# Attention scores as 128-row matmuls on two half-zeroed copies of Q, and router logits with the high tokens loaded once for eight columns, in an eight-core early-fusion transformer block

## The chip, the cores and the metric

The kernel runs on the 8 cores of one Trainium2 chip. Each core takes 4 of the 32 images and does the whole block for them; the cores exchange nothing. The metric is the device time of the slowest core, in microseconds (us).

## The reference, cut to what matters

Every image gives 325 tokens of width 192: a class token, 196 patches (a 768-long patch times a weight matrix) and 128 text tokens. On them runs one transformer block:

```
h = concat(cls, patches @ W_lin.T + b_lin, txt)            # 325 x 192
x = layernorm(h)
q, k, v = x @ qkv_w  -> 12 heads of 16;  q, k = rotary(rms_norm(q)), rotary(rms_norm(k))
scores = q @ k.T * 0.12, causal;  probs = softmax(scores);  h += (probs @ v) @ c_proj_w.T
x = layernorm(h)
shared = silu(x @ gate) * (x @ up) @ down                  # 192 -> 384 -> 192
p = sigmoid(x @ router_w + routing_bias)                   # 3 experts, the best 2 kept
h += shared + sum over the kept experts of expert(x) * p / sum(p kept)
```

## The kernel before, in words

Tokens lie in three tiles of 128, 128 and 70 columns (`TILES`, `COLS` = 326 in all, one of them padding). A program for each engine is written out by hand, and semaphores (`Signal`, `wait_ge`) tie them. After a start that takes images 1 and 2 side by side (b = 0 and 1 in the code), `turn(i)` runs for i = 1 to 4. In turn i TensorE does the FFN of image b3 = i - 1, and between its matmuls the attention of image b2 = i and the first projections of image b1 = i + 1. Turn 4 has the FFN of the last image alone.

Products that must be nearly exact in fp32 are split: an operand is a rounded high part plus a low part, both in the fp32r format. Q and K are stored so that the parts lie in partitions. `qt` and `kt` are 128 x 6 pairs x 326: of a pair of heads the first has partitions 0 to 63, the second 64 to 127. In its 64 partitions each head has its 16 dimensions four times, as high and low parts that meet the right partner; ScalarE writes Q from PSUM (`keep_q`, one activation for each group of two pairs), VectorE writes K (`keep_k`), and half of the rows are then doubled within the SBUF by DMAs of the SyncE queue (`double`: one for Q, two for K, in four batches m = 0 to 3 for an image; TensorE waits for the batch of its pair, `doubled(p)`).

The scores of a pair are two steps. The even step has keys 0 to 127 against all 326 queries and keys 256 on against the last 70 queries; the odd step has keys 128 to 255 against queries 128 on (198). Each is done for both heads, into two PSUM banks. `score_products` does it with 64-row matmuls: weights `kt[0:64]` or `kt[64:128]`, columns `qt` of the same rows. In a turn the steps lie among the FFN units (`unit`, 12 of them, each five gate matmuls and five up matmuls of 326 columns). `scores_after` places them: an odd step comes ten FFN matmuls behind its even step and the next even step five FFN matmuls behind that; each waits until the exponential of the step before has left the two banks (`exp_done`). Turn 1 has 8 steps (four had been done ahead of it, `early_score`), turns 2 and 3 have 12 each. The exponentials are ScalarE's, the causal masks GpSimd's (`mask_last`, `mask_full`), and `value` multiplies with V on 128 x 32 tiles of the array. At the top of turns 2 and 3 ScalarE keeps two groups of Q behind unit 0 and the third behind unit 1, and unit 2 waits for the first two (`qt_kept`, `kt_kept`).

`router` gives the three logits of each token from five products (high and low tokens against high and low weights, four columns each, the fourth padding), accumulated in PSUM; VectorE adds the bias (`route_bias`, two instructions).

Of the kernel before, what the change touches and what calls it, by code (L numbers as in the profile page):

```python
# [41 lines left out]
P = 128  # L42
# [83 lines left out]
def build(nc, x_cols, txt, w_tok, bias, w_a, w_b, w_ffn, w_route, w_down, b_router, rot_cos, rot_sin,  # L126
          mask, identity, out):
    with ExitStack() as ctx:
# [17 lines left out]
        power = sb("power", [P, 3, TILES])  # L146
        w_tok_s = sb("w_tok_s", [P, KT, DIM])
        wa_hi = sb("wa_hi", [P, W_ROWS], F32R)
# [7 lines left out]

        x_last = sb("x_last", [P, KT, SEEN])
        h0 = sb("h0", [P, BATCH, TILES, DIM])
# [15 lines left out]
        y_wide = sb("y_wide", [P, TILES, WIDE])  # L174
        row_sum = sb("row_sum", [P, TILES, HEADS])
# [42 lines left out]
        stored = signal("stored", 32)  # L218
        qk_doubled = [signal(f"qk_doubled_{m}", 48) for m in range(4)]

# [52 lines left out]
        route_biased = signal("route_biased", 1)  # L273
        route_seen = signal("route_seen", 1)
        gate_used = signal("gate_used", UNITS)
        h_ready = signal("h_ready", UNITS)
# [64 lines left out]
        def split_units(j):  # L341
# [4 lines left out]
        start_x = [raw[:, at:at + KT * SEEN].rearrange("p (j c) -> p j c", c=SEEN)  # L346
                   for at in range(x_at, x_at + (BATCH - 1) * KT * SEEN, KT * SEEN)] + [x_last[:]]

# [9 lines left out]
        def _(sp):  # L358
# [5 lines left out]

            sp.dma_start(w_tok_s[:], w_tok).then_inc(s_tok, 16)
            sp.dma_start(start_x[0], x_cols[0]).then_inc(s_x[0], 16)
# [25 lines left out]

            def double(m, pairs):

                kept, done = m % 2, qk_doubled[m].sem
                sp.dma_start(f32(qt[1 - kept:P:2, pairs, :]), f32(qt[kept:P:2, pairs, :])).then_inc(done, 16)
                sp.dma_start(f32(kt[1 - kept:P:4, pairs, :]), f32(kt[kept + 2:P:4, pairs, :])).then_inc(done, 16)
                sp.dma_start(f32(kt[3 - kept:P:4, pairs, :]), f32(kt[kept:P:4, pairs, :])).then_inc(done, 16)


            def double_all(b):

                for first, groups, ends in ((0, 1, (1, 2)), (2, GROUPS, (PAIRS, PAIRS))):
                    sp.wait_ge(kt_kept.sem, kt_kept.at(b, groups))
                    sp.wait_ge(qt_kept.sem, qt_kept.at(b, groups))
                    for m, end in zip((first, first + 1), ends):
                        double(m, slice(m, end, 2))

# [17 lines left out]
        def _(pe):  # L426
# [82 lines left out]
            def score(n, b):  # L509

                p = n // 2
                if n:
                    pe.wait_ge(exp_done.sem, exp_done.at(b, n))
                else:
                    pe.wait_ge(qt_kept.sem, qt_kept.at(b, GROUPS))
                    pe.wait_ge(kt_kept.sem, kt_kept.at(b, GROUPS))
                if n % 2 == 0:
                    pe.wait_ge(doubled(p).sem, doubled(p).at(b, 48))
                score_products(n, 0)

# [17 lines left out]
            def early_score(n):  # L538

                if n == 1:  # L540
                    pe.wait_ge(qt_kept.sem, qt_kept.at(1, GROUPS))
                    pe.wait_ge(kt_kept.sem, kt_kept.at(1, GROUPS))
                elif n > 1:
                    pe.wait_ge(exp_done.sem, exp_done.at(1, n - 1))
                if n % 2 == 0:
                    pe.wait_ge(doubled(n // 2).sem, doubled(n // 2).at(1, 48))
                score_products(n, EARLY_BANK[n % 2])


            def start_score(n):  # L550
# [7 lines left out]
                if n % 2 == 0:  # L558
                    pe.wait_ge(doubled(n // 2).sem, doubled(n // 2).at(0, 48))
                score_products(n, START_SCORE_BANK[n])  # L560
# [298 lines left out]
        def _(act):  # L859
# [54 lines left out]
            def keep_q(g, b):  # L914

                act.wait_ge(qk_turned.sem, qk_turned.at(b, 2 * g + 1))
                twice = shaped(ps[:], [[0, 2], [1, COLS]], KEEP_BANK[2 * g] * 512)
                copy(qt[:, 2 * g:2 * g + 2, :], twice).then_inc(qt_kept.sem, 1)

# [105 lines left out]
            def start_keep_q(g, b):  # L1025

                act.wait_ge(qk_turned.sem, qk_turned.at(b, 2 * g + 1))
                twice = shaped(ps[:], [[0, 2], [1, COLS]], START_KEEP_BANK[b][2 * g] * 512)
                copy(qt[:, 2 * g:2 * g + 2, :], twice).then_inc(qt_kept.sem, 1)

# [60 lines left out]
        def _(pool):  # L1091
# [78 lines left out]
        def _(dve):  # L1170
# [138 lines left out]
            def divide_rows(b):  # L1309
# [4 lines left out]
                v.reciprocal(row_sum[0:COLS2, 2, :], yr[0:COLS2, 2, :, HEAD_DIM]).then_inc(row_chain.sem, 1)  # L1314
                dve.wait_ge(row_chain.sem, row_chain.at(b, 2))
                for at, first in ((0, 0), (DIM, P // HEAD_DIM)):
                    n = HEADS - first
# [15 lines left out]
            def route_bias(b):  # L1333

                dve.wait_ge(router_done.sem, router_done.at(b, 1))
                z = shaped(ps[:], [[R_COLS, TILES - 1], [1, EXPERTS]], ROUTER_BANK * 512)
                v.tensor_tensor(route[:, 0, 0:TILES - 1], z, shaped(router_bias[:], [[0, TILES - 1], [1, EXPERTS]]), ALU.add)
                v.tensor_tensor(route[0:COLS2, 0, TILES - 1], ps[0:COLS2, ROUTER_BANK, (TILES - 1) * R_COLS:(TILES - 1) * R_COLS + EXPERTS],
                                router_bias[0:COLS2], ALU.add).then_inc(route_biased.sem, 1)

# [262 lines left out]
```

## Time and profile before

| | |
|---|---|
| median of 3 runs | 265.87 us (265.11 to 281.25) |
| the profiled execution | 265.78 us; span of its slowest core, core 3: 264.0 us |
| spans of the eight cores | 260.5 to 264.0 us, mean granted clock 0.974 to 0.992 |
| TensorE matmuls busy | 243.5 us, 92% of the span |
| TensorE weight loads busy | 210.0 us, 80% |
| VectorE, ScalarE, GpSimd busy | 170.2, 117.1 and 63.5 us (64, 44 and 24%) |
| chain that ended last | 68% TensorE, 14% VectorE, 5% SyncE's issues, 4% ScalarE, 4% GpSimd |

The span is one core's time from its first to its last instruction; the execution's own time is 1.8 us longer. A busy share is a mean over stages that have different limits, so the stage has to be looked up in which an instruction stands.

### The profile page before, as it was taken

Reading aid. Unit: us, or ns where it says so; the run is one execution under the profiler, and the core shown is the slowest. Engines: PE = TensorE matmul, PEld = TensorE weight load, DVE = VectorE, ACT = ScalarE, POOL = GpSimd, SP = SyncE. Lnnn points to the kernel's source line nnn. Section 1 sums busy time; section 2 is a strip of 40 time slices with the busy share of each in tenths; the row PEclk is TensorE's granted clock in tenths of the full one; section 3 lists DMA queues with packets and bytes.
Section 4 is the critical chain, followed back from the end, with each engine's and each line's share of the span. In section 5 each row is a group of like instructions: output and inputs, shape, how many; then the busy total and the mean of one; then the engine's idle time right before and its main releaser. Section 6 shows DMA issues by size and latency. Waiting matters only on the chain.

```text
span 264.0 us, 4597 instructions; the slowest of 8 cores (260.5 to 264.0 us)
## 1 busy us (share of the span) xinstructions
PE 243.5 (92%) x1771; PEld 210.0 (80%) x1771; DVE 170.2 (64%) x437; ACT 117.1 (44%) x243; POOL 63.5 (24%) x100
## 2 busy tenths in 40 slices
PE   6686988997949999999999999999999999999995
PEld 2666967556828889899898879989988798899994
DVE  7043499998995646479994445799744366446652
ACT  2032497877541466344355762454555421232200
POOL 2020200591290442034016440340044402000000
PEclk9797999999985999999999999999999999999999
DMA  6847960300300000000032000001210000100001
GB/s 158 276 119 231 343 220 30 128 2 28 127 0 2 0 0 2 1 2 1 0 115 77 0 4 0 4 0 33 98 63 2 0 2 0 35 7 0 2 0 38
DMA packets 8502, 14.19 MB, mean 54 GB/s; under 512 B 1676, under 2 KB 6944, under 8 KB 8352
## 3 DMA queue, kind: packets, MB, share of 16 engines
q1 hardware_dynamic: 8480, 13.89, 16.4%
q8 instruction: 14, 0.23, 0.3%
q14 instruction: 8, 0.07, 0.1%
HBM read 8.89 MB, written 1.00 MB: 37 GB/s over the span
## 4 chain that ended last, share of the span: by engine, by line
PE 68%; DVE 14%; SPq 5%; POOL 4%; ACT 4%; issue 2%; DMA 2%; POOLq 0%; DVEq 0%
PE ps L429 63%; PE ps L433 3%; DMA probs<-in_x_cols 2%; PE ps L654 1%; POOL probs L1104 1%; DVE rms L1253 1%; POOL rstd L1112 1%; SPq L363 1%; ACT probs L891 1%; ACT wide L871 1%; DVE stats L1218 1%; DVE o L1202 1%; DVE rms L1273 1%; DVE kt L1306 1%; SPq L373 1%
## 5 line engine op out<-in xcount | busy, mean ns | idle before, releaser
L429 PE MATMUL ps<-xt,wf 128*128 128x326 f32 x480 | 84.3, 326 | 0.0
L429 PEld LDWEIGHTS ps<-xt,wf 128*128 128x128 f32 x480 | 74.1, 193 | 4.0 <-issue 0.5
L429 PE MATMUL ps<-w_down_s,ht 128*128 128x192 f32 (+1 forms) x288 | 50.1, 328 | 1.2 <-DVE o L1202 1.2
L1177 DVE SCALAR_TENSOR_TENSOR raw_apart<-raw_apart,ps 128x326 f32<-128x326 f32 x48 | 23.7, 493 | 41.4 <-ACT raw_apart L879 41.3
L429 PEld LDWEIGHTS ps<-w_down_s,ht 128*128 128x128 f32 (+1 forms) x288 | 44.2, 174 | 4.0 <-DVE o L1202 1.9
L891 ACT ACTIVATE probs<-ps 128x792 f32<-128x792 f32 (+1 forms) x48 | 31.9, 668 | 25.7 <-PE ps L429 25.6
L879 ACT ACTIVATE raw_apart<-ps 128x326 f32<-128x326 f32 x48 | 21.2, 441 | 32.9 <-PE ps L429 32.0
L1104 POOL TENSOR_TENSOR probs<-probs,causal 128x512 f32<-128x512 f32 x24 | 28.7, 1194 | 17.7 <-ACT probs L891 17.5
L1184 DVE TENSOR_TENSOR ht<-raw_apart,ps 128x326 f32<-128x326 f32 x48 | 23.8, 495 | 1.6
L1097 POOL TENSOR_TENSOR probs<-probs,causal 69x140 f32<-69x140 f32 x24 | 12.5, 519 | 50.0 <-ACT probs L891 49.9
L429 PE MATMUL ps<-w_tok_s,probs 128*128 128x192 f32 (+1 forms) x72 | 15.4, 380 | 5.6 <-DMA probs<-in_x_cols 5.6
L871 ACT ACTIVATE wide<-h,rstd 128x192 f32<-128x192 f32 (+1 forms) x30 | 14.4, 518 | 13.5 <-POOL rstd L1116 13.5
L429 PE MATMUL ps<-qt,kt 64*128 64x326 f32 (+1 forms) x144 | 19.4, 320 | 0.2
L429 PEld LDWEIGHTS ps<-w_tok_s,probs 128*128 128x128 f32 (+1 forms) x72 | 13.1, 197 | 7.8 <-issue 6.7
L429 PEld LDWEIGHTS ps<-qt,kt 64*128 64x128 f32 (+1 forms) x144 | 10.5, 168 | 10.1 <-issue 8.4
L1202 DVE SCALAR_TENSOR_TENSOR o<-ps,route,o 128x192 f32<-128x192 f32 (+1 forms) x36 | 13.2, 409 | 7.2 <-PE ps L429 7.2
L1110 POOL TENSOR_TENSOR rstd<-mean_var,power 128x3 f32<-128x3 f32 x8 | 2.2, 270 | 65.0 <-DVE mean_var L1223 65.0
L429 PE MATMUL ps<-probs,v_ones 128*32 128x326 f32 (+2 forms) x288 | 15.2, 351 | 1.0 <-POOL probs L1104 1.0
L429 PE MATMUL ps<-wa_hi,xt 128*128 128x288 f32 (+1 forms) x48 | 13.8, 303 | 1.6 <-DVE xt L1230 1.3
L429 PEld LDWEIGHTS ps<-probs,v_ones 128*32 128x32 f32 (+1 forms) x288 | 8.7, 114 | 7.2 <-issue 2.8
L862 ACT ACTIVATE xt<-ps 128x326 fp32r<-128x326 f32 x16 | 6.5, 453 | 12.6 <-PE ps L433 12.5
L1306 DVE CAST kt<-ps 128x652 fp32r<-128x652 f32 x12 | 9.6, 830 | 1.6 <-PE ps L654 1.6
(115 smaller groups left out, 330.8 us busy)
## 6 DMA issues: line engine op xcount, KB each, us to landing
probs<-in_x_cols SPq DMA_DIRECT2D x3, 591.0 KB, 7.3
ht<-in_w_ffn SPq DMA_DIRECT2D x2, 768.0 KB, 8.5
raw_apart<-in_w_ffn SPq DMA_DIRECT2D x2, 768.0 KB, 12.4
qt<-qt SPq DMA_DIRECT2D x8, 163.0 KB, 2.2
kt<-kt SPq DMA_DIRECT2D x16, 81.5 KB, 2.0
w_down_s<-in_w_down SPq DMA_DIRECT2D x1, 1152.0 KB, 10.2
out<-o SPq DMA_DIRECT2D x4, 192.0 KB
qt<-qt SPq DMA_DIRECT2D x8, 81.5 KB, 2.0
```

What stands on the lines that cost most here:

```text
L429: return nc.tensor.matmul(dst, lhs, rhs, start=first, stop=last)
L433: return nc.tensor.transpose(dst, src, ident[0:n, 0:n])
L862: return nc.scalar.activation(dst, src, ACT.Copy)
L871: return nc.scalar.activation(dst, src, ACT.Identity, bias=coef[:, 3, t:t + 1], scale=coef[:, 0, t:t + 1])
L879: nc.scalar.activation(tanh_g[:, k % 2, :], ps[:, GATE[k % 3], 0:COLS], ACT.Tanh, scale=0.5).then_inc(tanh_done.sem, 1)
L891: nc.scalar.activation(dst, src, ACT.Exp, scale=ATTN_SCALE / ROOT_GAIN ** 2).then_inc(exp_done.sem, 1)
L1097: nc.gpsimd.tensor_tensor(d, d, shaped(causal[0:REAL2], [[0, 2], [1, COLS2]]), ALU.mult).then_inc(masked.sem, 1)
L1104: nc.gpsimd.tensor_tensor(d, d, shaped(causal[:], [[0, 2], [0, 2], [1, P]]), ALU.mult).then_inc(masked.sem, 1)
L1177: v.scalar_tensor_tensor(out=gated[:, k % 2, :], in0=tanh_g[:, k % 2, :], scalar=1.0, in1=ps[:, GATE[k % 3], 0:COLS], op0=ALU.add, op1=ALU ...
L1184: v.tensor_tensor(ht[:, k, :], gated[:, k % 2, :], ps[:, UP[k % 3], 0:COLS], ALU.mult).then_inc(h_ready.sem, 1)
L1202: last = v.scalar_tensor_tensor(out=o[0:c, t, :], in0=d, scalar=route[0:c, 6, t, e - 1:e], in1=o[0:c, t, :], op0=ALU.mult, op1=ALU.add)
L1306: v.tensor_copy(kt[:, 2 * g:2 * g + 2, :], twice).then_inc(kt_kept.sem, 1)
```

## The change

For images 2 to 4 the scores become 128-row matmuls. The weights are then both heads' K, `kt[:, p, ...]`, and each head has a copy of Q in which the other head's 64 rows are zero: `qt` keeps the first head's rows and has zeros in 64 to 127, the new `qt_up` has zeros in 0 to 63 and the second head's rows. The zeros are written once by GpSimd, between the masks of image 1 and those of image 2. ScalarE writes Q with two activations of 64 partitions in place of one of 128, and the doubling of Q is two DMAs in place of one (so the semaphore's count goes from 48 to 64). Image 1 keeps the old form. The router's high tokens are loaded once and multiplied with the high and low weights side by side (8 columns), so 4 matmuls stand for 5 in each tile; the columns of the low weights are added by VectorE, with two more instructions. To have room, `w_tok_s`, `x_last` and `y_wide` share one buffer `once`; `divide_rows(0)` waits for the last embedding.

```diff
+        once = sb("once", [P, KT * DIM + KT * SEEN])      # w_tok_s, x_last; later y_wide
+        qt_up = sb("qt_up", [P, PAIRS, COLS], F32R)
-        qk_doubled = [signal(f"qk_doubled_{m}", 48) for m in range(4)]
+        qk_doubled = [signal(f"qk_doubled_{m}", 64) for m in range(4)]
+        def q_halves(b):
+            return (qt[:], qt_up[:] if later(b) else qt[:])
...
-            def double(m, pairs):
+            def double(m, pairs, b):
                 kept, done = m % 2, qk_doubled[m].sem
-                sp.dma_start(f32(qt[1 - kept:P:2, pairs, :]), f32(qt[kept:P:2, pairs, :])).then_inc(done, 16)
+                for q, row in zip(q_halves(b), (0, H)):
+                    sp.dma_start(f32(q[row + 1 - kept:row + H:2, pairs, :]),
+                                 f32(q[row + kept:row + H:2, pairs, :])).then_inc(done, 16)
...
-                score_products(n, 0)
+                score_whole(n, b, 0)
+            def score_whole(n, b, bank):
+                p = n // 2
+                for j, q in enumerate(q_halves(b)):
+                    if n % 2 == 0:
+                        mm(ps[:, bank + j, 0:COLS], kt[:, p, 0:P], q[:, p, :], True, True)
+                    else:
+                        last = mm(ps[:, bank + j, 0:COLS1], kt[:, p, P:2 * P], q[:, p, P:COLS], True, True)
+                if n % 2 == 0:
+                    for j, q in enumerate(q_halves(b)):
+                        last = mm(ps[0:COLS2, bank + j, P_LAST:P_MID], kt[:, p, tile_cols(2)], q[:, p, tile_cols(2)], True, True)
+                last.then_inc(score_done.sem, 1)
...
             def early_score(n):
+                if n == 0:
+                    pe.wait_ge(s_zero, 2)
-                score_products(n, EARLY_BANK[n % 2])
+                score_whole(n, 1, EARLY_BANK[n % 2])
...
             def router(b):
+                both = wr[:, 0:2, :].rearrange("p w c -> p (w c)")
                 for t in range(TILES):
-                    for n, (w, x) in enumerate(((0, 0), (1, 0), (0, 1), (2, 2), (2, 3))):
-                        last = mm(ps[0:TILE_COLS[t], ROUTER_BANK, t * R_COLS:(t + 1) * R_COLS],
-                                  xt2[:, x, tile_cols(t)], wr[:, w, :], n == 0, n == 4)
+                    at, out_rows = 2 * t * R_COLS, ps[0:TILE_COLS[t], ROUTER_BANK]
+                    mm(out_rows[:, at:at + 2 * R_COLS], xt2[:, 0, tile_cols(t)], both, True, False)
+                    for w, x in ((0, 1), (2, 2), (2, 3)):
+                        last = mm(out_rows[:, at:at + R_COLS], xt2[:, x, tile_cols(t)], wr[:, w, :], False, x == 3)
...
-                copy(qt[:, 2 * g:2 * g + 2, :], twice).then_inc(qt_kept.sem, 1)
+                for q, rows in zip(q_halves(b), (slice(0, H), slice(H, P))):
+                    twice = shaped(ps[rows], [[0, 2], [1, COLS]], KEEP_BANK[2 * g] * 512)
+                    last = copy(q[rows, 2 * g:2 * g + 2, :], twice)
+                last.then_inc(qt_kept.sem, 1)
...
             for p in range(PAIRS):
                 mask_last(p, 0)
                 mask_full(p, 0)
+            nc.gpsimd.memset(f32(qt_up[0:H]), 0.0).then_inc(s_zero, 1)
+            pool.wait_ge(score_done.sem, score_done.at(0, 2 * PAIRS))
+            pool.wait_ge(masked.sem, masked.at(0, 2 * PAIRS))
+            nc.gpsimd.memset(f32(qt[H:P]), 0.0).then_inc(s_zero, 1)
+            pool.wait_ge(s_zero, 2)
```

`start_keep_q` is changed like `keep_q` for image 2. `route_bias` becomes four VectorE instructions in two steps: low columns plus bias, then the high columns plus that.

## Rows read from the trace of the kernel before

**Rows 1.** Busy time by engine in image 4's score stage, us from the span's start

```profile
188.57:207.50 18.93, 18.93 (x123) 15.40 (x122) 8.41 (x18) 10.51 (x19) 8.67 (x11) 1.00 0.11 41
```

**Rows 2.** Timeline of turn 1's score stage: start us, us, what, and the idle before

```profile
95.10 1.77 PE L429 MATMUL ps<-xt,wf 128*128 128x326 f32 x10
...
96.80 0.36 PE L429 MATMUL ps<-qt,kt 64*128 64x198 f32 x2
...
97.09 1.01 PE L429 MATMUL ps<-xt,wf 128*128 128x326 f32 x5
...
97.20 0.51 ACT L891 ACTIVATE probs<-ps 128x396 f32<-128x396 f32 x1 [0.16 <-PE ps L429]
...
98.03 0.45 PE L429 MATMUL ps<-qt,kt 64*128 64x326 f32 x4
...
98.41 1.77 PE L429 MATMUL ps<-xt,wf 128*128 128x326 f32 x10
```

**Rows 3.** Timeline of TensorE in turn 4: the router between FFN units

```profile
233.87 1.49 PE L429 MATMUL ps<-wr,xt 128*128 128x4 f32 x15
235.22 13.90 PE L429 MATMUL ps<-xt,wf 128*128 128x326 f32 x90
```

**Rows 4.** Timeline of TensorE in the output projection, 192 columns

```profile
116.96 0.27 PE L429 MATMUL ps<-wa_lo,yt 128*128 128x192 f32 x1
117.06 0.27 PE L429 MATMUL ps<-wa_hi,yt 128*128 128x192 f32 x1
```

**Rows 5.** Timeline of TensorE where FFN matmuls meet transposes, turn 2

```profile
129.81 1.80 PE L429 MATMUL ps<-xt,wf 128*128 128x326 f32 x10
131.44 1.11 PE L654 MATMUL ps<-ident_r,qk_split 128*128 128x128 f32 x12
```

**Rows 6.** Instructions that read or write the tile qt: ns min/median/max

```profile
L396 SPq DMA_DIRECT2D qt<-qt x16: 499/594/659, 43.6 to 190.8; - x16
...
DMA to landing us min/median/max: 1.9/2.2/2.5
```

**Rows 7.** Timeline at the top of turn 2

```profile
132.00 1.32 ACT L862 ACTIVATE qt<-ps 128x652 fp32r<-128x652 f32 x2
...
132.95 0.51 SPq L396 DMA_DIRECT2D qt<-qt  x1
...
134.42 2.52 PE L429 MATMUL ps<-xt,wf 128*128 128x326 f32 x15
...
136.87 0.45 PE L429 MATMUL ps<-qt,kt 64*128 64x326 f32 x4
```

**Rows 8.** Timeline of the start, image 2's Q and image 1's projection

```profile
58.98 1.20 POOL L1104 TENSOR_TENSOR probs<-probs,causal 128x512 f32<-128x512 f32 x1 [0.37 <-ACT probs L891]
...
59.48 2.15 DVE L1298 TENSOR_TENSOR qk_split<-rotated,qk_split 128x384 fp32r<-128x384 f32 x3
...
62.10 0.71 ACT L862 ACTIVATE qt<-ps 128x652 fp32r<-128x652 f32 x1
...
62.72 1.47 ACT L862 ACTIVATE wf<-raw_apart 128x1536 fp32r<-128x1536 f32 x1
...
65.38 0.78 ACT L862 ACTIVATE yt<-ps 128x326 fp32r<-128x326 f32 x2 [0.58 <-PE ps L433]
...
67.41 0.95 DVE L1458 TENSOR_TENSOR wf<-ht,wf 128x768 fp32r<-128x768 f32 x1
...
68.38 0.95 DVE L1459 TENSOR_TENSOR wf<-ht,wf 64x768 fp32r<-64x768 f32 x1
...
68.82 0.45 PE L429 MATMUL ps<-qt,kt 64*128 64x326 f32 x4
```

**Rows 9.** Timeline of VectorE: the same line without and beside GpSimd's masks

```profile
39.39 1.50 DVE L1292 TENSOR_TENSOR rotated<-rotated,rms 128x384 f32<-128x384 f32 x3
...
54.98 4.04 DVE L1292 TENSOR_TENSOR rotated<-rotated,rms 128x384 f32<-128x384 f32 x3
```

**Rows 10.** Timeline of GpSimd: a memset

```profile
0.83 1.06 POOL L1155 MEMSET v_ones<- 128x1152 f32 x1
```

More of the change, by code:

```diff
@@ L146, in build @@
         power = sb("power", [P, 3, TILES])
-        w_tok_s = sb("w_tok_s", [P, KT, DIM])
+        once = sb("once", [P, KT * DIM + KT * SEEN])
+        w_tok_s = once[:, 0:KT * DIM].rearrange("p (j c) -> p j c", c=DIM)
+        x_last = once[:, KT * DIM:KT * DIM + KT * SEEN].rearrange("p (j c) -> p j c", c=SEEN)
         wa_hi = sb("wa_hi", [P, W_ROWS], F32R)
@@ L218, in build @@
         stored = signal("stored", 32)
-        qk_doubled = [signal(f"qk_doubled_{m}", 48) for m in range(4)]
+        s_zero = ctx.enter_context(nc.semaphore("other_rows_zeroed"))
+        qk_doubled = [signal(f"qk_doubled_{m}", 64) for m in range(4)]
         n1_turned = signal("n1_turned", 2)
@@ L274, in build @@
         route_seen = signal("route_seen", 1)
+        route_low = signal("route_low_added", 1)
         gate_used = signal("gate_used", UNITS)
@@ L346, in build @@
         start_x = [raw[:, at:at + KT * SEEN].rearrange("p (j c) -> p j c", c=SEEN)
-                   for at in range(x_at, x_at + (BATCH - 1) * KT * SEEN, KT * SEEN)] + [x_last[:]]
+                   for at in range(x_at, x_at + (BATCH - 1) * KT * SEEN, KT * SEEN)] + [x_last]
         block = ctx.enter_context(nc.Block())
@@ L363, in load_text @@
                 sp.dma_start(h0[0:REAL2, b, 2, :], txt[b, TXT1:TXT, :]).then_inc(s_txt[b], 16)
-            sp.dma_start(w_tok_s[:], w_tok).then_inc(s_tok, 16)
+            sp.dma_start(w_tok_s, w_tok).then_inc(s_tok, 16)
             sp.dma_start(start_x[0], x_cols[0]).then_inc(s_x[0], 16)
@@ L406, in double_all @@
                     for m, end in zip((first, first + 1), ends):
-                        double(m, slice(m, end, 2))
+                        double(m, slice(m, end, 2), b)
             def turn(i, D, L, A, F):
@@ L558, in start_score @@
                 if n % 2 == 0:
-                    pe.wait_ge(doubled(n // 2).sem, doubled(n // 2).at(0, 48))
+                    pe.wait_ge(doubled(n // 2).sem, doubled(n // 2).at(0, 64))
                 score_products(n, START_SCORE_BANK[n])
@@ L1027, in start_keep_q @@
                 act.wait_ge(qk_turned.sem, qk_turned.at(b, 2 * g + 1))
-                twice = shaped(ps[:], [[0, 2], [1, COLS]], START_KEEP_BANK[b][2 * g] * 512)
-                copy(qt[:, 2 * g:2 * g + 2, :], twice).then_inc(qt_kept.sem, 1)
+                if b == 0:
+                    twice = shaped(ps[:], [[0, 2], [1, COLS]], START_KEEP_BANK[b][2 * g] * 512)
+                    copy(qt[:, 2 * g:2 * g + 2, :], twice).then_inc(qt_kept.sem, 1)
+                    return
+                for q, rows in zip(q_halves(b), (slice(0, H), slice(H, P))):
+                    twice = shaped(ps[rows], [[0, 2], [1, COLS]], START_KEEP_BANK[b][2 * g] * 512)
+                    last = copy(q[rows, 2 * g:2 * g + 2, :], twice)
+                last.then_inc(qt_kept.sem, 1)
             def start_keep_y(g):
@@ L1315, in divide_rows @@
                 dve.wait_ge(row_chain.sem, row_chain.at(b, 2))
+                if b == 0:
+                    dve.wait_ge(s_first_embedded, BATCH)
                 for at, first in ((0, 0), (DIM, P // HEAD_DIM)):
@@ L1335, in route_bias @@
                 dve.wait_ge(router_done.sem, router_done.at(b, 1))
[L1336 to L1339, printed above, removed]
+                z, z_low = (shaped(ps[:], [[2 * R_COLS, TILES - 1], [1, EXPERTS]], ROUTER_BANK * 512 + low * R_COLS)
+                            for low in range(2))
+                z2, z2_low = (ps[0:COLS2, ROUTER_BANK, at:at + EXPERTS]
+                              for at in (2 * (TILES - 1) * R_COLS, (2 * TILES - 1) * R_COLS))
+                v.tensor_tensor(route[:, 0, 0:TILES - 1], z_low, shaped(router_bias[:], [[0, TILES - 1], [1, EXPERTS]]), ALU.add)
+                v.tensor_tensor(route[0:COLS2, 0, TILES - 1], z2_low, router_bias[0:COLS2], ALU.add).then_inc(route_low.sem, 1)
+                dve.wait_ge(route_low.sem, route_low.at(b, 1))
+                v.tensor_tensor(route[:, 0, 0:TILES - 1], z, route[:, 0, 0:TILES - 1], ALU.add)
+                v.tensor_tensor(route[0:COLS2, 0, TILES - 1], z2, route[0:COLS2, 0, TILES - 1], ALU.add).then_inc(route_biased.sem, 1)
             def route_sum(b):
```

8 lines of the change are left out of this document (3 added, 5 removed).

## The prediction

> **What bounds the kernel now.** I looked first at the spans and granted clocks of the cores (the slowest is the profiled one, and they lie within 1.4%), then at busy time by stretch, then at the timeline of the stretches that the change touches. In the score stage of a turn TensorE is busy in every nanosecond at a granted clock of 1.00, and ScalarE, VectorE and GpSimd for about half of it [rows 1]. So there a shorter piece of TensorE work is worth its length, until another engine's result comes too late. The start is another regime: one engine hands to the next, and a few hundred nanoseconds on ScalarE or VectorE move everything behind them.
>
> What a score step costs is read from the starts of neighbouring runs in the timeline [rows 2]. Ten FFN matmuls and what follows them take 1.70 us (95.10 to 96.80), five take 0.94 (97.09 to 98.03); the five between them cost 0.76, 0.152 each. Turn 4's 90 give 0.153 [rows 3]. Ten are thus 1.52, and a gap of 0.18 is left ahead of the odd step, the same ahead of the even one. The steps themselves take 0.29 (odd) and 0.38 (even, to 98.41). A period, from one odd step to the next, is 15 FFN matmuls and two steps: 3.31 us, of which 2.28 are FFN and 1.03 are the two score steps with their gaps.
>
> Is the gap the change of array shape, from 128 rows to 64 and back, or the wait on a semaphore? Where FFN matmuls meet transposes, which also wait but keep 128 rows, ten FFN matmuls take 1.63 us to the next start, 1.52 plus 0.11 [rows 5]; part of the gap stays there, most of it not. The Trainium skill says the same in "TensorEngine Tiling (Array Packing)", Key Properties: changing the tiling mode drains the engine. By that rule, the trace agrees.
>
> **The score steps after.** One head's matmul now follows the other's instead of running beside it. The trace has no 128-row matmul of 198 or 70 columns, so their prices are bounded by neighbours. A matmul with 192 columns and a 128-wide weight load starts 0.10 to 0.11 behind the one before [rows 4]; that is more than 192 columns need at 2.4 GHz (0.08), so the load sets it. The router's 15 matmuls of 4 columns, which are nothing but loads, take 1.35 us: ten 128-wide ones at 0.11 leave 0.25 for five 70-wide ones, 0.05 each [rows 3]. An odd step is then two loads, 0.22. An even step is 0.15 + 0.15 for the two 326-column matmuls, 0.05 to 0.06 for the second small load, and 0.11 for the load of the FFN weights, which the last small matmul is too short to hide: 0.47. Together 0.69 in place of 1.03, so 0.34 less per pair. Turns 1 to 3 have 4 + 6 + 6 = 16 pairs: -5.4 us. In turns 2 and 3 the last odd step goes over to `value`, whose 32-wide tiles ask for a change of shape in any case; the gap only moves to the other side, 0.2 back each: +0.4. The four early scores of the start stand in a stretch that other engines pace; I count nothing there. If that cover were gone, they would bring another 0.7.
>
> A rule speaks against the change: the same page, Theoretical Speedup, credits a contraction of at most 64 rows with up to twice the speed when two row tiles run together, and that is given up here. The sum above has that loss in it: 0.69 per pair is more than the 0.67 that the steps took without their gaps [rows 2], so the whole gain is the gaps.
>
> **What comes too late next.** The odd step is followed by only five FFN matmuls before the next even step, which must wait for the odd exponential. Now the exponential starts 0.40 behind the odd step and takes 0.51: it ends 0.91 behind the step's start, while the even step starts 1.23 behind it (96.80, 97.20, 98.03 in rows 2): 0.32 to spare. Afterwards the even step would be due 0.22 + 0.76 = 0.98 behind the odd one's start and its weight load 0.15 earlier, at 0.83. The second matmul of the odd step starts 0.11 later than now, but loads its weights under the first, so the exponential ends at 0.92 or so, and the load is 0.09 late, minus what the hidden load could spare (0.04): 0.05 to 0.06, and somewhat more twice a turn, where ScalarE is at the norm. There are 3 + 5 + 5 = 13 such places; I take 0.07: +0.9. From below the cost is nothing, from above 0.15 each, 2.0 us.
>
> **The top of turns 2 and 3.** An activation of 652 columns takes 0.71 [rows 8], one every 0.61 when two follow each other [rows 7]. The new ones have 64 partitions instead of 128. Two VectorE subtractions of one shape take 0.95 us at 128 partitions and 0.95 at 64 [rows 8], so I count each activation in full; from below, half. The two Q groups become four activations, 132.00 + 3 x 0.61 + 0.71 = 134.54, and unit 2, which started at 134.42, waits for them: +0.14. Queued behind them on ScalarE is unit 1's tanh, which the FFN needs only two units later. The first doubling batch is worse off. SyncE's queue issued it at 132.95 [rows 7]; it must now wait for both halves of group 0, at 132.00 + 0.61 + 0.71 = 133.32, and has four issues of 0.6 in place of three. The fourth starts at 133.35 + 1.8 = 135.15, and a doubling lands 1.9 to 2.5 us after its issue, 2.0 to 2.2 in the middle [rows 6]: 137.2. The first score step stood at 136.87; with its gap gone and unit 2 a little later it would be due at 136.8, so it waits 0.4 or 0.5. With unit 2's wait that is 0.6 a turn, +1.2 for two; bounds 0.2 and 1.0 a turn. Batches 1 to 3 are needed 3.3, 6.6 and 9.9 us later, less what is saved, and their queue of 2.4 us each keeps ahead of that.
>
> **The router.** One 128-wide load less in two tiles, one 70-wide less in the third: 0.11 + 0.11 + 0.05 = 0.27 for each of four images, -1.1. It lies on TensorE's path in every turn. Twice the columns in the first product is still shorter than its load. VectorE's two extra instructions are a few tenths of a microsecond in a chain that TensorE asks for only after `value(2)` and three products of `down`. I cost them at nothing; uncovered they would be 0.25 an image.
>
> **The start.** ScalarE keeps image 2's Q between image 1's tasks: Q group 0 at 62.10, the FFN weights at 62.72 (1.47), Q group 1, then at 65.38 image 1's `yt` at the moment TensorE has turned it (it waited 0.58 for it) [rows 8]. With two activations for each group `yt` starts at 62.10 + 4 x 0.61 + 1.47 = 66.0, less 0.1 as one instruction starts a little before the last has ended: +0.55, on the chain of the residual sum, the second norm and the first FFN unit. From below nothing, from above 1.3 (if both are paid whole). GpSimd's zeros: 1152 columns took 1.06 [rows 10], so 1956 take 1.8, and two of them reach from the end of image 1's last mask (58.98 + 1.20 = 60.2 [rows 8]) to 63.8. The first early score, which waits for them, stands at 68.82 [rows 8]. Hidden, with 5 us to spare; `divide_rows(0)` waits for embeddings already done.
>
> **The sum.** -5.4 + 0.4 + 0.9 + 1.2 - 1.1 + 0.55 = -3.45 us. The profiled execution took 265.78 (its span 264.0 and 1.8 around it), and the median of the runs shown is 265.87, so I set 265.8 - 3.4 = 262.4 us.
>
> **Rivals.**
> - All is hidden. The exponential, the doubling and the 64-partition copies come in time: -5.4 + 0.4 - 1.1 + 0.2 = -5.9, with a little of the waits 260.2. For it: ScalarE is half idle [rows 1]. Against: the five-matmul interval is short by the arithmetic above.
> - The waits bind. 13 x 0.15 + 2 x 1.0 in place of 2.1 in all, and 1.0 at the start: -5.4 + 0.4 + 2.0 + 2.0 - 1.1 + 1.0 = -1.1, 264.7.
> - Slower: the gap is not the shape. If the gap of 0.18 belongs to the semaphore wait on a score's first load, it stays, and the serial matmuls only add. A pair costs 0.69 + 0.36 + 0.11 for a load that nothing hides = 1.16 in place of 1.03, 16 x 0.13 = +2.1; with +1.2 at the turns, +0.55 at the start and -1.1 for the router, 268.5. It decides, and the kernel is slower, from where about 0.27 of the 0.36 per pair stays (4.35 us of other gain over 16 pairs). Against it speaks the transition that keeps 128 rows [rows 5].
> - The zeros lock VectorE out. Three instructions of one VectorE line take 1.50 us alone and 4.04 beside GpSimd's masks [rows 9], so the two contend for something. If the memsets take it too, the last two low parts of image 2's Q and K (line 1298 at 59.48, three, ending at 61.63 [rows 8]) wait for one memset each, 2 x 1.8 = 3.6 us on the way to TensorE's transposes and, behind them, image 1's projection: -3.45 + 3.6, 266. The Trainium skill, "SBUF — State Buffer", names the case: a VectorE instruction with two SBUF inputs is shut out only by a GpSimd one that reads SBUF, and a memset reads nothing. The masks do read, so the rows allow that rule but have no memset beside such an instruction.
>
> **How the numbers follow.** The forecast has 0.50, "all hidden" 0.20, "the waits bind" 0.20, "the gap stays" 0.05, "locked out" 0.05. The range must leave out no more than 2 in 10, so it takes in both neighbours with a little beyond them: 259.8 to 265.2. The likeliest case by itself spans 261.3 to 263.5. 2% is 5.3 us, about what a measurement of this kernel can tell from no change; faster by that means under 260.5, which is most of "all hidden" and the edge of the forecast: 0.19. Slower by over 2% (271.2) needs the gap to stay and waits to bind: 0.02. The rest is 0.79.
>
> **What would show it.** Score matmuls in the profile after read 128*128 with 128x326, 128x198 and 128x70. A period from odd step to odd step should be 3.0 to 3.1 us where it was 3.31, without the gap ahead of the steps. ScalarE's exponential should be named as what ended a wait of TensorE before even steps, and the doubling DMAs or ScalarE's Q at the first step of turns 2 and 3. The router should take 1.08 in place of 1.35 in turn 4. In the start, `yt` should be kept about half a microsecond later. I would be wrong if the period stayed at 3.3 (the gap stays), if it fell below 2.95 (no wait), or if VectorE's line 1298 in image 2 stretched beside a memset.

## The result and the profile after

The changed kernel is slower: the ratio to the kernel before is 1.015, 95% interval 1.008 to 1.022, so by 0.8 to 2.2% (268.99 and 269.18 us against 264.3 to 265.9). The ratio leaves out executions in which one die ran at a lower clock; they come with either kernel. The prediction of 262.4 us and its range up to 265.2 are missed; only its two least likely rivals, 0.05 each, lay above that range, at 266 and 268.5.

The loss has one place. This table is worked out from the starts of instructions in the two traces, each number the median of the eight cores, in us. "First score to yt" goes from the first score step of image 1 to ScalarE's first copy into `yt`; "FFN n" from the first FFN weight load of turn n to that of the next (FFN 4 to the end of the span). "Half clock" is the length of the stretches granted at half clock between 38 and 72 us.

| | first score to yt | half clock | yt to FFN 1 | FFN 1 | FFN 2 | FFN 3 | FFN 4 |
|---|---|---|---|---|---|---|---|
| before | 18.35 | 0 | 15.65 | 48.18 | 51.69 | 47.72 | 34.69 |
| after | 25.92 | 13.65 | 15.65 | 46.79 | 51.12 | 46.50 | 34.14 |

The turns gain 3.73 us in sum. The start loses 7.57, before any 128-row score has run. TensorE's timeline there, slowest core (start us, us, what, and in brackets the idle time before and what ended it):

```profile
46.22 0.45 PE L439 MATMUL ps<-qt,kt 64*128 64x326 f32 x4
...
48.75 0.45 PE L439 MATMUL ps<-qt,kt 64*128 64x326 f32 x4 [0.74 <-DMA kt<-kt]
49.13 0.59 PE L439 MATMUL ps<-once 128*128 128x192 f32 x2
...
51.54 0.70 PE L439 MATMUL ps<-qt,kt 64*128 64x326 f32 x4 [1.01 <-DMA kt<-kt]
52.17 1.01 PE L439 MATMUL ps<-once 128*128 128x192 f32 x2
```

These are image 1's scores, 64-row matmuls as before: its first, third and fifth step. The third and the fifth wait for a doubling of K, and behind the fifth step two embedding matmuls of the same shape take 1.01 where they took 0.59. SyncE's queue shows why the doubling is late:

```profile
42.35 1.19 SPq L405 DMA_DIRECT2D qt<-qt  x2
43.58 0.60 SPq L407 DMA_DIRECT2D kt<-kt  x1
...
44.89 1.23 SPq L405 DMA_DIRECT2D qt<-qt  x2
46.17 0.59 SPq L407 DMA_DIRECT2D kt<-kt  x1
46.80 0.59 SPq L408 DMA_DIRECT2D kt<-kt  x1
```

`double` loops over `q_halves(b)`. For image 1 that is `(qt, qt)`, so it too has its one Q transfer cut into two halves, for nothing. Every batch has four issues of 0.6 us, one starting 0.6 to 0.65 us behind the other. In the kernel before, the queue's first issue and the second batch's first and last are these:

```profile
43.59 0.56 SPq L396 DMA_DIRECT2D qt<-qt  x1
...
45.42 0.58 SPq L396 DMA_DIRECT2D qt<-qt  x1
...
46.67 0.58 SPq L398 DMA_DIRECT2D kt<-kt  x1
```

There the second batch's last issue is 3.08 us behind the queue's first, in the changed kernel 4.45 (42.35 to 46.80): 1.4 later. The other part of the loss is the clock. Busy time of PE, PEld, DVE, ACT and POOL by stretch, then the granted clock, the DMA share and GB/s, the changed kernel:

```profile
46.00:51.00 5.00, 3.69 (x21) 2.12 (x20) 4.69 (x14) 2.95 (x5) 2.49 (x4) 1.00 0.35 99
51.00:58.00 7.00, 6.46 (x25) 3.53 (x26) 3.17 (x5) 2.66 (x4) 4.20 (x5) 0.51 0.19 51
58.00:65.00 7.00, 7.00 (x44) 3.18 (x48) 0.00 (x0) 3.38 (x6) 2.61 (x5) 0.51 0.00 0
```

TensorE was busy for 3.69 of the 5 us before 51. In the kernel before the same stage, nowhere at half clock between 38 and 72 us, reads:

```profile
47.00:52.00 5.00, 4.95 (x31) 2.84 (x29) 4.79 (x9) 3.90 (x7) 3.25 (x4) 1.00 0.40 144
```

In the changed kernel the granted clock falls to half, 1.2 GHz instead of 2.4, and stays there for 13.65 us on half of the cores and 10.2 on the rest. On the core shown it falls at 51.2, in the second wait. The kernel before has waits for these doublings too, on six cores, but none over 0.34 us.

In the turns the new scores do what was forecast. Turn 1, to be read against [rows 2]:

```profile
97.16 0.26 PE L439 MATMUL ps<-qt,kt 128*128 128x198 f32 x1
97.26 0.27 PE L439 MATMUL ps<-qt_up,kt 128*128 128x198 f32 x1
97.37 0.93 PE L439 MATMUL ps<-xt,wf 128*128 128x326 f32 x5
97.57 0.50 ACT L919 ACTIVATE probs<-ps 128x396 f32<-128x396 f32 x1 [0.52 <-PE ps L439]
98.12 0.19 PEld L439 LDWEIGHTS ps<-qt,kt 128*128 128x128 f32 x1
98.14 0.40 PE L439 MATMUL ps<-qt,kt 128*128 128x326 f32 x1
98.38 0.31 PE L439 MATMUL ps<-qt_up,kt 128*128 128x326 f32 x1
...
100.20 0.26 PE L439 MATMUL ps<-qt,kt 128*128 128x198 f32 x1
```

The period is 3.04 us (97.16 to 100.20) where it was 3.31. The even step starts 0.98 behind the odd one, and its second matmul 0.24 behind its first, where the price was 0.15: 0.09 is lost there. It is the forecast wait for the exponential, which ends at 97.57 + 0.50 = 98.07; the step's first weight load starts at 98.12, 0.09 behind the FFN's last load. On all eight cores the load engine stands idle before the even step at all 13 places that the prediction counted, 0.09 in the median, with the exponential as what ended it. Turn 1's first even step, which follows no exponential, has its second matmul 0.15 behind its first.

The gap is gone as well. The even step starts 0.77 behind the first of five FFN matmuls (97.37 to 98.14), where 0.94 was read in [rows 2], although it waits on the same semaphores; ahead of the odd step 0.06 is left (1.58 from 98.62 to 100.20 for ten, which cost 1.52). The router in turn 4, against [rows 3], takes 1.06 us where it took 1.35:

```profile
237.72 1.20 PE L439 MATMUL ps<-wr,xt 128*128 128x8 f32 x12
238.78 13.70 PE L439 MATMUL ps<-xt,wf 128*128 128x326 f32 x90
```

FFN matmuls alone have changed too: the 90 behind the router took 13.90 in the kernel before [rows 3] and take 13.70. The top of turn 2, against [rows 7], has waits of the two kinds that were forecast, one of them at another step (core 0; SPq is SyncE's queue, issue start and length):

```profile
137.68 0.71 ACT L890 ACTIVATE qt<-ps 64x652 fp32r<-64x652 f32 x1
138.40 0.71 ACT L890 ACTIVATE qt_up<-ps 64x652 fp32r<-64x652 f32 x1
...
139.86 0.71 ACT L890 ACTIVATE qt_up<-ps 64x652 fp32r<-64x652 f32 x1
...
140.62 2.52 PE L439 MATMUL ps<-xt,wf 128*128 128x326 f32 x15 [0.35 <-ACT qt_up L890]
142.99 0.39 PE L439 MATMUL ps<-qt,kt 128*128 128x326 f32 x1
143.55 0.60 SPq L408 DMA_DIRECT2D kt<-kt  x1
146.75 0.39 PE L439 MATMUL ps<-qt,kt 128*128 128x326 f32 x1 [0.57 <-DMA kt<-kt]
```

Four copies take from 137.68 to 140.57, 2.89 us, and unit 2 waits for them. The profile's 0.35 counts from the end of the six transposes ahead of it, which is modelled; from their start to unit 2's it is 0.95 us where it was 0.43, on all cores and in turn 3 too, so the wait costs 0.52. The first score step has no wait. The second or third even step has, on six of the eight cores (0.36 to 0.69): here the batch's last issue is at 143.55, and lands at 146.6, 3.1 us later.

The start, against [rows 8]:

```profile
65.56 1.93 DVE L1339 TENSOR_TENSOR qk_split<-rotated,qk_split 128x384 fp32r<-128x384 f32 x3
65.94 1.73 POOL L1198 MEMSET qt_up<- 64x1956 f32 x1
67.72 1.73 POOL L1201 MEMSET qt<- 64x1956 f32 x1
67.92 0.71 ACT L890 ACTIVATE qt<-ps 64x652 fp32r<-64x652 f32 x1
68.64 0.71 ACT L890 ACTIVATE qt_up<-ps 64x652 fp32r<-64x652 f32 x1
69.37 1.48 ACT L890 ACTIVATE wf<-raw_apart 128x1536 fp32r<-128x1536 f32 x1
...
72.33 0.78 ACT L890 ACTIVATE yt<-ps 128x326 fp32r<-128x326 f32 x2
```

`yt` is copied 4.41 us behind the first copy of Q; before, 3.28 (62.10 to 65.38). A copy of 64 partitions takes the 0.71 that one of 128 takes, but what follows it starts 0.72 to 0.74 behind it and no longer 0.61, whatever buffer it goes to: the copy into `wf` starts 0.73 behind one of 64 partitions here and 0.62 behind one of 128 before [rows 8]. The zeros cost nobody anything: they end at 69.45, and the first early score, which waits for them, is at 75.47. The VectorE line of three runs from 65.56 to 67.49. In both kernels its first instruction lies beside GpSimd's last mask (0.95 us, and 1.18 before), so the 1.93 and the 2.15 of the whole line do not compare. The second and the third lie beside the first memset and take 0.66 and 0.58, where they took 0.65 and 0.55 with nothing beside them.

### The profile page after: what moved, and what is told of

It reads as the page before. It is cut to its first block, busy times and chain, and to the rows that moved or that the text cites. A ratio compares the mean times of both kernels' runs of the same rounds, so it can differ in the third digit from the quotient of the medians.

```text
span 267.2 us, 4612 instructions; the slowest of 8 cores (265.2 to 267.2 us)
## 1 busy us (share of the span) xinstructions
PE 242.6 (91%) x1759; PEld 214.5 (80%) x1759; DVE 167.2 (63%) x445; ACT 124.1 (46%) x252; POOL 66.5 (25%) x102
## 3 DMA queue, kind: packets, MB, share of 16 engines
q1 hardware_dynamic: 8736, 13.90, 17.1%
## 4 chain that ended last, share of the span: by engine, by line
PE 62%; DVE 13%; SPq 8%; ACT 5%; DMA 4%; POOL 4%; issue 3%; POOLq 0%; DVEq 0%
PE ps L439 59%; PE ps L443 2%; SPq L405 2%; DMA probs<-in_x_cols 2%; DMA kt<-kt 2%; DVE rms L1294 1%; POOL rstd L1148 1%; DVE kt L1347 1%; SPq L407 1%; ACT wide L899 1%; ACT qt_up L890 1%; ACT qt L890 1%; DVE o L1243 1%; DVE stats L1259 1%; DVE rms L1314 1%
## 5 line engine op out<-in xcount | busy, mean ns | idle before, releaser
L439 PE MATMUL ps<-xt,wf 128*128 128x326 f32 x480 | 82.7, 323 | 0.7 <-ACT qt_up L890 0.7
L1133 POOL TENSOR_TENSOR probs<-probs,causal 69x140 f32<-69x140 f32 x24 | 11.9, 497 | 51.5 <-ACT probs L919 51.5
L439 PE MATMUL ps<-qt,kt 128*128 128x326 f32 (+5 forms) x90 | 21.4, 336 | 2.4 <-DMA kt<-kt 2.3
L439 PEld LDWEIGHTS ps<-qt,kt 128*128 128x128 f32 (+3 forms) x90 | 13.0, 197 | 8.5 <-ACT probs L919 4.0
L439 PE MATMUL ps<-once,probs 128*128 128x192 f32 (+1 forms) x72 | 14.3, 359 | 5.4 <-DMA probs<-in_x_cols 5.4
L439 PEld LDWEIGHTS ps<-once,probs 128*128 128x128 f32 (+1 forms) x72 | 12.3, 186 | 7.4 <-issue 4.7
L439 PE MATMUL ps<-probs,v_ones 128*32 128x326 f32 (+2 forms) x288 | 16.2, 368 | 0.8 <-POOL probs L1140 0.8
L1252 DVE TENSOR_TENSOR h<-ps,bias_rows 128x192 f32<-128x192 f32 (+1 forms) x8 | 2.4, 346 | 15.8 <-PE ps L439 15.8
```

The source lines that it names most:

```text
L439: return nc.tensor.matmul(dst, lhs, rhs, start=first, stop=last)
L1133: nc.gpsimd.tensor_tensor(d, d, shaped(causal[0:REAL2], [[0, 2], [1, COLS2]]), ALU.mult).then_inc(masked.sem, 1)
```

## The experiments

Two theories stand at the outset. *Doubling*: the useless second Q transfer of image 1 makes the score steps late, those waits bring TensorE to half clock, and the new form itself gains as forecast. *Form*: the zeroed halves, the four early 128-row scores or the copies of ScalarE cost the start its time. The segments of all kernels, as in the table above, each the median of eight cores; the column "units 2" runs from turn 2's first FFN weight load to its last. The table's medians hide single cores: in experiments 1 and 8 three and four cores have one stretch of 3.41 us at half clock.

| | edit | first score to yt | half clock | FFN 1 | FFN 2 | units 2 | FFN 3 | FFN 4 |
|---|---|---|---|---|---|---|---|---|
| before | | 18.35 | 0 | 48.18 | 51.69 | 25.35 | 47.72 | 34.69 |
| after | | 25.92 | 13.65 | 46.79 | 51.12 | 25.16 | 46.50 | 34.14 |
| 1 | after, image 1's Q doubled by one DMA | 19.51 | 1.71 | 47.00 | 50.89 | 24.93 | 46.48 | 34.14 |
| 2 | before, image 1's Q doubled by two | 24.56 | 13.65 | 48.45 | 51.70 | | 47.73 | 34.69 |
| 3 | before, router alone | 18.28 | 0 | 47.71 | 51.40 | 25.35 | 47.44 | 34.40 |
| 4 | after, eight filling matmuls | 21.70 | 0 | 46.77 | 51.24 | 25.29 | 46.48 | 34.13 |
| 5 | 1, FFN weights behind `yt` | 18.22 | 0 | 46.72 | 50.97 | 25.02 | 46.49 | 34.13 |
| 6 | 1, K doubled ahead of Q | 19.37 | 0 | 46.38 | 50.67 | 24.72 | 46.44 | 34.15 |
| 7 | 1, 5 and 6, two filling matmuls | 18.31 | 0 | 46.62 | 50.49 | 24.53 | 46.44 | 34.15 |
| 8 | 1, second Q copy not doubled | 19.45 | 1.71 | 46.71 | 50.40 | 24.44 | 46.45 | 34.16 |

**Experiment 1: three issues for image 1.** The 128-row scores, zeros, copies and the router stay.

```diff
 def double(m, pairs, b):
     kept, done = m % 2, qk_doubled[m].sem
-    for q, row in zip(q_halves(b), (0, H)):
-        sp.dma_start(...)
+    if not later(b):
+        sp.dma_start(f32(qt[1 - kept:P:2, pairs, :]), f32(qt[kept:P:2, pairs, :])).then_inc(done, 16)
+    else:
+        for q, row in zip(q_halves(b), (0, H)):
+            sp.dma_start(...)
```

with the waits for image 1 and those counted on from it at 48 in place of 64.

> The changed kernel, but image 1's Q is doubled by one DMA again (three issues in a batch; images 2 to 4 keep four). Theory A, the fourth issue for image 1 makes TensorE wait for a doubling at the third and fifth score step of the start (0.74 and 1.01 us), and its clock then falls to half for 10 to 14 us: both go, the start is about 6.8 us shorter, 262 us in all, no stretch at half clock between 45 and 65 us. Theory B, the start is slower for another reason (the shared buffer, the memory layout, the shape of the early scores): it stays near 269 us, with the half clock still there.

Measured: ratio 0.992 (0.988 to 0.997). The start falls from 25.92 to 19.51; the turns keep their gain. So 6.4 of the 7.57 us were this one transfer in each batch, and the form is not to blame for them. The execution whose trace is read here took 268.6 us, where those behind the ratio took 262.6 to 265.1; one of its eight cores is 5 us longer than the rest. Core 5 (span 266.8, the others 257.8 to 261.7), timeline, then a window as above:

```profile
50.83 0.59 SPq L411 DMA_DIRECT2D kt<-kt  x1
...
54.54 0.70 PE L442 MATMUL ps<-qt,kt 64*128 64x326 f32 x4 [1.74 <-DMA kt<-kt]
```

```profile
54.00:64.00 10.00, 9.46 (x52) 4.64 (x52) 2.39 (x6) 3.69 (x6) 3.91 (x6) 0.52 0.00 0
```

The fourth batch was issued in time and landed 3.6 us later instead of about 2. One wait of 1.74 follows, and 10 us at half clock. The view of the DMA queues for 50 to 55 us on this core has, beside the doublings, one packet of another kind (packets, MB, share of 16 engines):

```profile
q8 instruction: 1, 0.02, 1.7%
```

It is a fetch of instructions, 16 KB, in flight from 51.84 for 1.38 us, between the doubling's issue and its landing. Such a packet goes with every late landing on record. The traces of all ten kernels hold 4512 doublings. For 544 of them a 16 KB instruction packet starts between 1.5 us before the issue and the landing; 151 of these land more than 2.75 us behind their issue, up to 4.2. Of the other 3968 none does, their median is 1.94. The kernel before has such landings too, and 146 of the 151 lie at the top of turn 2. No run moves a fetch, so that it delays the doublings is what the traces suggest and not shown by an edit.

**Experiment 2: the doubling alone, in the kernel before.**

```diff
-    sp.dma_start(f32(qt[1 - kept:P:2, pairs, :]), f32(qt[kept:P:2, pairs, :])).then_inc(done, 16)
+    if b == 0:
+        for row in (0, H):
+            sp.dma_start(f32(qt[row + 1 - kept:row + H:2, pairs, :]),
+                         f32(qt[row + kept:row + H:2, pairs, :])).then_inc(done, 16)
+    else:
+        sp.dma_start(f32(qt[1 - kept:P:2, pairs, :]), f32(qt[kept:P:2, pairs, :])).then_inc(done, 16)
```

> The kernel before with nothing changed but the doubling of image 1's Q, split into two DMAs (four issues in a batch instead of three). Theory A: the whole loss of the start appears in the kernel before, 265.5 + 6.8 = 272 us, with two waits for a doubling DMA and a long stretch at half clock. Theory B: at most the bare queue time, under 1 us, 265.5 to 266.5.

Measured: ratio 1.025 (1.023 to 1.028). Without any 128-row score or zero, the kernel before gets the same waits and the same half clock. Timeline of core 1, then a window:

```profile
50.03 0.45 PE L434 MATMUL ps<-qt,kt 64*128 64x326 f32 x4 [0.71 <-DMA kt<-kt]
...
52.82 0.46 PE L434 MATMUL ps<-qt,kt 64*128 64x326 f32 x4 [1.00 <-DMA kt<-kt]
```

```profile
58.00:65.00 7.00, 7.00 (x44) 3.38 (x44) 0.00 (x0) 2.50 (x4) 3.27 (x4) 0.54 0.00 0
```

The start goes from 18.35 to 24.56, +6.2. Undone in one kernel and done alone in the other, the transfer is worth 6.4 and 6.2 us. Experiments 1 and 2 settle the place of the larger part of the loss.

**Experiment 3: the router alone, in the kernel before.** Its edit is the `router` and `route_bias` part of the change.

> The kernel before with the router change alone. The prediction's term is -1.1 us (0.27 for each of four images): 264.4. If VectorE's two added instructions came into the chain, it would give back 0.25 an image: 265.4.

Measured: ratio 0.994 (0.989 to 0.999). In turns 2 to 4 the FFN segment is shorter by 0.29, 0.28 and 0.29, where 0.27 was forecast for each; turn 1 shows 0.47. The extra VectorE instructions are hidden.

**Experiment 4: the waits without the half clock.** How much of the loss is the waiting, and how much the clock? Filling matmuls, whose result nobody reads, go into a free bank ahead of the two steps that wait; the transfers stay as in the changed kernel.

```diff
+                if n in (2, 4):
+                    for _ in range(4):
+                        mm(ps[:, WARM_BANK[0], 0:512], wa_hi[:, 0:P], wa_hi[:, 0:512], True, True)
```

> The changed kernel with four extra 512-column matmuls ahead of the third and ahead of the fifth score step of image 1, in TensorE's waits for the doubling. Theory A in two parts: the waits stay (they are the queue's), but if it is the idle time in them that halves the clock, the clock stays whole and some 5 us come back: 264 us. If the half clock has another cause than TensorE's idle time there, the time stays at 269 us or above.

Measured: 266.4 and 267.3 us, against 269.0 and 269.2; the 264 that were expected put the clock's part at some 5 us. Core 5, timeline and windows:

```profile
49.63 1.21 PE L439 MATMUL ps<-wa_hi 128*128 128x512 f32 x4
50.77 0.45 PE L439 MATMUL ps<-qt,kt 64*128 64x326 f32 x4
...
56.00 0.45 PE L439 MATMUL ps<-qt,kt 64*128 64x326 f32 x4 [0.78 <-DMA kt<-kt]
```

```profile
51.00:58.00 7.00, 6.22 (x38) 3.68 (x36) 6.07 (x10) 3.90 (x6) 4.80 (x7) 1.00 0.31 87
58.00:65.00 7.00, 6.58 (x95) 3.82 (x91) 2.87 (x5) 4.67 (x10) 5.80 (x6) 1.00 0.00 0
```

TensorE works ahead of the third and the fifth step, and the clock stays full to 67 us on every core. The start falls from 25.92 to 21.70: the half clock cost 4.2 us. What stays over experiment 1's 19.51, 2.2 us, is the lateness of the transfers, not the filling: the fourth batch lands 7.72 us behind the first score step where it lands 5.55 in the kernel before, and the seventh step, the last line above, follows it at 7.85 where it stood at 5.68 (medians of the cores).

**Experiment 5: image 2's second Q group and image 1's `yt` ahead of the last FFN weights.** On experiment 1, `ffn_high(SPLIT_PARTS - 1)` moves behind the early exponentials.

```diff
     start_keep_q(0, 1)
-    ffn_high(SPLIT_PARTS - 1)
     ...
+    ffn_high(SPLIT_PARTS - 1)
     act.wait_ge(n2_ready...)
```

> The changed kernel with three issues for image 1, and ScalarE's last FFN weight rounding (1.47 us) moved in the start from between the two first Q groups of image 2 to behind the early exponentials. If the two added Q activations cost the start 0.55 us through image 1's yt, that comes back: 0.5 us less than with three issues alone (ratio to before about 0.990). If yt was not on the path, no difference (0.992).

Measured: ratio 0.989 (0.984 to 0.995). The start falls from 19.51 to 18.22, that of the kernel before. ScalarE's rows of this kernel (core 1), and of experiment 1 (core 0):

```profile
62.17 0.71 ACT L893 ACTIVATE qt<-ps 64x652 fp32r<-64x652 f32 x1
...
65.44 0.78 ACT L893 ACTIVATE yt<-ps 128x326 fp32r<-128x326 f32 x2 [0.39 <-PE ps L446]
```

```profile
61.45 0.71 ACT L893 ACTIVATE qt<-ps 64x652 fp32r<-64x652 f32 x1
...
65.86 0.78 ACT L893 ACTIVATE yt<-ps 128x326 fp32r<-128x326 f32 x2
```

From the first copy of Q to `yt` 3.27 us, and again a wait for TensorE stands ahead of it; in experiment 1 it is 4.41 without a wait. So the rest of the start's loss, 1.16, was ScalarE's order.

**Experiment 6: K doubled ahead of Q.** K is ready before Q at the top of turns 2 and 3; on experiment 1, the queue no longer waits for Q first (for images 2 to 4; image 1 keeps its order).

```diff
-    sp.wait_ge(qt_kept.sem, qt_kept.at(b, groups))
     for m, end in zip((first, first + 1), ends):
-        double(m, slice(m, end, 2), b)
+        double_k(m, slice(m, end, 2), b)
+        if m == first:
+            sp.wait_ge(qt_kept.sem, qt_kept.at(b, groups))
+        double_q(m, slice(m, end, 2), b)
```

> The changed kernel with three issues for image 1; for images 2 to 4 SyncE doubles K first and only then waits for Q. The batches are through the queue 0.6 us earlier: TensorE's wait of 0.57 us for the second batch in turn 2 should vanish, and the same in turn 3, about 1.1 us less than with three issues alone (ratio 0.988). If the queue's lateness there is covered by another wait, no difference.

Measured: ratio 0.987 (0.981 to 0.993). Top of turn 2, core 1:

```profile
134.45 0.50 SPq L404 DMA_DIRECT2D kt<-kt  x1
...
136.44 2.52 PE L455 MATMUL ps<-xt,wf 128*128 128x326 f32 x15 [0.33 <-ACT qt_up L906]
...
141.78 0.40 PE L455 MATMUL ps<-qt,kt 128*128 128x326 f32 x1
```

On this core no transfer is waited for at the second even step. On four of the other seven one still is, for 0.33 to 1.06 us, now for the second copy of Q; so turn 2's units take 24.72 instead of 24.93, 0.2 less where some 0.5 was expected, and turn 3 gains nothing. Turn 1 is 0.6 shorter (47.00 to 46.38), which the edit's reason does not explain. The wait of unit 2 for ScalarE's copies, 0.33, stays: that is the four activations and no transfer. In the start, this core has a fourth batch that lands 3.5 us behind its issue, a wait of 1.70 for it and 6.8 us at half clock.

**Experiment 7: all of it.** Experiments 1, 5 and 6 and one filling matmul ahead of each of two steps.

```diff
+                if n in (2, 4):
+                    mm(ps[:, WARM_BANK[0], 0:512], wa_hi[:, 0:P], wa_hi[:, 0:512], True, True)
```

> Both of those together, and one 512-column matmul ahead of the third and of the fifth score step of image 1 to keep TensorE busy there. The sum of the parts: 0.5 + 1.1 us less than with three issues alone, 261.5 us (ratio about 0.985), and no core with a stretch at half clock between 45 and 65 us. If the small waits left in the start are what still trips single cores' clocks, the slowest core's time scatters less than with three issues alone.

Measured: ratio 0.985 (0.980 to 0.990), median 261.9, lowest 260.3 us. It is faster than both kernels. Start 18.31, no core at half clock from its first score step to 73 us, and turns of 46.62, 50.49, 46.44 and 34.15. Its interval overlaps those of experiments 5 and 6, so what each of them adds is read from the segments, not from the time.

**Experiment 8: the fourth issue taken away.** On experiment 1, the second copy of Q is not doubled for images 2 to 4, so half of that copy's rows are never written for the image in hand.

```diff
-    for q, row in zip(q_halves(b), (0, H)):
+    for q, row in zip(q_halves(b)[:1], (0,)):
```

> The changed kernel with three issues for image 1, and for images 2 to 4 the second Q copy is not doubled (that half of the scores is left out of the computation in its missing rows), so that every batch has three issues. The fourth issue's price in turns 2 and 3 by itself: the prediction had 0.4 to 0.5 a turn at the first step, the trace of the changed kernel has 0.57 at the second batch of turn 2. Expected 1.0 us less than with three issues for image 1 alone (ratio 0.989); if only ScalarE's four activations cost there, no difference.

Measured: ratio 0.986 (0.982 to 0.990). Turn 2's units take 24.44 in place of 24.93, as long as turn 3's (24.45, which were 24.48); turns 1, 3 and 4 differ from experiment 1 by 0.3 or less. The fourth issue of a batch thus costs turn 2, where late landings are, about 0.5 us and turn 3 nothing. The four copies of ScalarE stay here, and with them unit 2's wait.

## Why the prediction was wrong

**The step that failed** is "The start". Under it the text priced ScalarE's copies and GpSimd's zeros for image 2 and never walked SyncE's queue for image 1, whose doublings it thereby put at nothing; the description ahead of it said that "Image 1 keeps the old form". The scores do. `double` does not: `q_halves(0)` returns `qt` twice, and so each of image 1's batches got a fourth issue. The working was at hand. The median issue takes 0.594 [rows 6]. In the kernel before, the second batch's last issue is at 46.67 and lands 1.9 to 2.2 later, 48.6 to 48.9; the third step that needs it stands at 48.96. With a margin of 0.1 to 0.4, one more issue of 0.6 in each of two batches had to bring a wait of 0.8 to 1.1; measured is 0.74. The fourth batch, with four more issues ahead of it, 2.4 us, had to be some 2.2 late; experiment 4 leaves 2.2. That would have moved the forecast to 264.6, inside the range. The other 4.2 us, the half clock that came with such waits, no row of the kernel before's start announced.

**The start's own term** was +0.55 and is +1.13 (4.41 against 3.28). The text took 0.61 from one copy to the next, from two copies of 128 partitions [rows 7]. Behind a copy of 64 partitions it is 0.72 to 0.74. It chose full price per activation rather than half, which was right, at too low a price.

**The score pairs** were priced at -0.34 a pair with 0.07 given back, a period of 3.04; it is 3.04, and the wait for the exponential is there at all 13 places, 0.09 for 0.07. The gap went with the 64-row form, as was said, but the argument for it was weak: by [rows 5] ten FFN matmuls ahead of transposes leave a gap of 0.11, which is most of the 0.18 and not, as the text has it, the smaller part. The measured period decides it, not that row.

**The top of the turns.** Unit 2's wait costs 0.52 where 0.14 was forecast, by the same 0.72 in place of 0.61 and more. The first step's wait of 0.4 to 0.5 did not come, in turn 2 or 3. That turn 3's units gained what was forecast for it (6 x 0.34 - 0.2 - 5 x 0.07 - 0.6 = 0.89, measured 25.35 to 24.49, 0.86) is therefore partly luck: 0.52 at unit 2 stands for the 0.6 in sum. In turn 2 a wait at the second or third even step came on top, at a batch of which the text said that its queue keeps ahead. It had counted each landing at 2.0 to 2.2, and this one took 3.1. Turn 2's units thus gained only 0.19 (25.35 to 25.16), 0.42 in experiment 1 and 0.91 with the fourth issue gone (24.44).

**The router** is right: 0.27 forecast, 0.29 (1.35 to 1.06) measured. **The zeros** are right, and the rival "The zeros lock VectorE out" falls: the two instructions beside a memset take 0.66 and 0.58 us, against 0.65 and 0.55. By the rule in "SBUF — State Buffer" of the Trainium skill, section "SBUF: two separate sides", that a VectorE instruction with two SBUF inputs is shut out only by a GpSimd one that reads SBUF, the trace agrees.

**All turns together** were forecast at -4.0 (-5.4 + 0.4 + 0.9 + 1.2 - 1.1). They gave -3.77 in experiment 1 (182.28 to 178.51). That this is so near is luck in part, for two gains in it were in no sum: turn 4, which has no scores, is 0.26 shorter than with the router alone (34.40 to 34.14), in its FFN matmuls, 0.153 to 0.151 each, and turn 1 gained 0.47 by the router's change alone, 0.2 more than its matmuls. Why is open in both. With +1.16 at the start that is -2.6; the ratio of experiment 1 says -2.0, -0.8 to -3.2. The kernel as it was described, with image 1 left alone, is by that ratio and the 265.8 us that the forecast starts from at 263.8 us, 262.6 to 265.0, inside the range.

**Rivals.** "All is hidden" fails by the waits, "The gap is not the shape" by the period. "The waits bind" was nearest, in kind: a doubling that lands too late. But it had them in turns 2 and 3, and no price for what half clock adds.

## What to carry to other kernels

When a helper's signature changes, follow every caller with its own arguments through every queue, those too that the change says it leaves alone: here one needless 0.6 us issue in each of four batches cost more than 16 shortened pairs brought in. In a stage where TensorE only just keeps busy, waits of 0.7 to 1 us must be priced with the time at half clock that may come with them (here 2.2 us of lateness and 4.2 of clock); a few filling matmuls ahead of the wait show how much is which. A forecast wait may stand on the row of the weight loads and not on that of the matmuls: read both before calling it absent. Where 64-row pairs stand singly between 128-row matmuls, read the gaps around them before crediting them with running side by side. When a total comes out near, check it term by term: here an unforeseen gain covered part of a loss.

## What the runs showed of the hardware

- With waits of 0.74 and 1.01 us in a stretch with TensorE busy for 3.69 of 5 us, the granted clock fell to half for 10.2 to 13.65 us, although TensorE was then busy for 6.46 and 7.00 of 7 us. Two 192-column matmuls took 1.01 us in place of 0.59. Waits of up to 0.34 us at image 1's score steps, in the kernel before, were not followed by half clock.
- One wait of 1.74 us, behind a single late transfer, was followed by 10.2 us at half clock on one core, +5 us or more of its span; one of 1.70 in experiment 6 by 6.8 us.
- Doublings landed about 1.94 us behind their issue. 151 of 4512 took more than 2.75 us, up to 4.2, and each of these had a 16 KB instruction packet beside it; none of the 3968 without one was that late. That the one delays the other is not shown by a run.
- An activation of 652 columns takes 0.71 us on 64 partitions as on 128, but the next starts 0.72 to 0.74 behind it on 64 and 0.61 on 128.
- Between FFN matmuls, a 64-row score step had a gap of 0.18 us ahead of it; a 128-row step at the same place and behind the same semaphores had 0.01 (even) or 0.06 (odd).
- Two VectorE instructions with two SBUF inputs took 0.66 and 0.58 us beside a GpSimd memset, 0.65 and 0.55 without it.
